# Routing and placing a batch's tokens ahead of the next batch's feed-forward input

## The edit

VectorE's `add_residual` is cut in two: the residual stays, and the moments and the centring become `centre`. In a batch's turn VectorE now routes batch b-1 directly behind the residual of batch b, centres batch b, places batch b-1, and then does the feed-forward input, relu and RMS norm. On TensorE the transposes of batch b+2 and the logits come ahead of the value product, and `sim` comes behind `prefix`. On ScalarE `hT_of` comes ahead of `v_evac`.

```diff
@@ -522,21 +522,21 @@
                 o_of(b)
                 if b >= 1:
                     tp_xn(b - 1)
-                if b + 1 < B:
-                    v_of(b + 1)
+                if b + 2 < B:
+                    tp_x(b + 2)
                 if b == 1:
                     pe.wait_ge(wT_ready, 4)
                 if b >= 1:
                     logits_of(b - 1)
-                if b + 2 < B:
-                    tp_x(b + 2)
                 if b + 1 < B:
-                    sim(b + 1)
+                    v_of(b + 1)
                 else:
                     pe.wait_ge(sh_loaded, 48)
                     shared_up(0)
                 if b >= 1:
                     prefix(b - 1)
+                if b + 1 < B:
+                    sim(b + 1)
                 if b + 2 < B:
                     g_of(b + 2)
 
@@ -702,6 +702,8 @@
                 js = slice(NT * b, NT * b + NT)
                 dve.wait_ge(gated_done, b + 1)
                 dve.tensor_tensor(res[:, js, :], res[:, js, :], gated[:, :, :], ALU.add).then_inc(res_done, 1)
+
+            def centre(b):
                 dve.wait_ge(res_done, b + 1)
                 stats(b, res, bn2, mv2, ln2)
                 if b:
@@ -853,14 +855,15 @@
             for b in range(B):
                 gate_attention(b)
                 add_residual(b)
-                ffn_input(b)
                 if b >= 1:
                     route(b - 1)
+                centre(b)
+                if b >= 1:
+                    place(b - 1)
+                ffn_input(b)
                 if b + 1 < B:
                     relu(b + 1)
                 rms_norm(b)
-                if b >= 1:
-                    place(b - 1)
             route(B - 1)
             place(B - 1)
 
@@ -1036,11 +1039,11 @@
                     g_evac(b + 1)
                 if b >= 1:
                     xnT_evac(b - 1)
+                if b + 2 < B:
+                    hT_of(b + 2)
                 if b + 1 < B:
                     v_evac(b + 1)
                 ln2_root(b)
-                if b + 2 < B:
-                    hT_of(b + 2)
                 squares_of(b)
                 rms_root(b)
 
```

## The program it belongs to

```python
h = _layernorm(x) * (1 + ca) + sa
x = x + ga * attention(h)                       # windowed, square of relu in place of softmax
h = _layernorm(x) * (1 + cb) + sb
xn = _rmsnorm(h, norm_w)                        # residual of the feed-forward part is h
scores = softmax(xn @ gate_w.T)                 # 32 experts
topk_w, topk_ids = top_k(scores, 4)             # weights then divided by their sum
pos = rank of the (token, choice) pair among the pairs of its expert, in order of tokens
buf[expert, pos] = xn[token]                    # 128 * 2 slots each, later ones dropped
eo = (silu(buf @ w13_gate) * (buf @ w13_up)) @ w2
routed[token] += eo[expert, pos] * topk_w
x = x + gb * (h + routed + shared_expert(xn))
```

## Baseline

| what | us |
|---|---|
| time, median of 3 runs (lowest to highest) | 193.2 (192.83 to 193.54) |
| time of the profiled execution | 192.98 |
| its span in the trace | 191.3 |
| busy in the span: TensorE | 154.1 |
| VectorE | 118.5 |
| GpSimd | 82.1 |
| ScalarE | 68.2 |
| scatters of rows to slots (L1137), 32, busy | 32.7 |

### One profiled run, no edit

One profiled execution on the slowest core, in us unless ns is written; L12 is line 12 of the kernel. 1 busy time (PEld: TensorE's weight loads), 2 busy tenths in 40 slices (PEclk: granted clock), 3 DMA queues, 4 the chain that ended last, 5 costly groups with the idle time before them and its releaser, 6 DMA issues.

```text
span 191.3 us, 3428 instructions
## 1 busy us (share of the span) xinstructions
PE 154.1 (81%) x819; PEld 127.3 (67%) x820; DVE 118.5 (62%) x399; ACT 68.2 (36%) x153; POOL 82.1 (43%) x99
## 2 busy tenths in 40 slices
PE   7699999969569719800499998999899889994992
PEld 5254788858448618600399977998799778783781
DVE  6224689698999694960116746676567766711695
ACT  3314345453423400400254533454444577701110
POOL 7000000002778777774004747667676764740000
PEclk9999999999975966995569999999999999999699
DMA  5999499999972323222736899999999994218982
GB/s 172 386 384 424 149 273 422 424 409 338 363 276 95 112 89 113 89 109 85 234 91 181 256 339 271 368 330 291 296 312 339 313 340 148 84 63 309 410 297 86
DMA packets 31400, 48.15 MB, mean 252 GB/s; under 512 B 3935, under 2 KB 26245, under 8 KB 30352
## 3 DMA queue, kind: packets, MB, share of 16 engines
q1 hardware_dynamic: 27032, 37.74, 58.5%
q0 software_dynamic: 3792, 8.53, 12.1%
q10 hardware_dynamic: 552, 1.58, 2.1%
HBM read 29.59 MB, written 20.20 MB: 260 GB/s over the span
## 4 chain that ended last, share of the span: by engine, by line
PE 41%; DVE 21%; DMA 12%; issue 11%; POOL 8%; ACT 4%; POOLq 1%; DVEq 0%; SPq 0%; ACTq 0%
PE bank L597 15%; PE bank L608 8%; POOL slots L1137 7%; DMA contrib<-sb_eo,sb_back_i 6%; PE bank L583 5%; PE bank L471 3%; DMA sb_contrib<-contrib 3%; PE bank L370 2%; DVE sb_bn L664 2%; PE bank L655 2%; DVE sb_res L962 2%; DVE sb_contrib L952 1%; DMA sb_xin<-slots 1%; DVE sb_gated L697 1%; DVE sb_res L704 1%
## 5 line engine op out<-in xcount | busy, mean ns | idle before, releaser
L1215 POOL DMA_INDIRECT contrib<-sb_eo,sb_back_i x47 | 46.0, 979 | 35.6 <-DVE sb_back_i L908 18.7
L1137 POOL DMA_INDIRECT slots<-sb_rows,sb_slot_i x32 | 32.7, 1023 | 51.4 <-DVE sb_slot_i L787 41.9
L597 PE MATMUL bank<-sb_xT,sb_w_sb 128*128 128x128 f32 (+3 forms) x256 | 40.5, 303 | 3.1 <-issue 1.1
L597 PEld LDWEIGHTS bank<-sb_xT,sb_w_sb 128*128 128x128 f32 x256 | 35.7, 199 | 5.1 <-issue 4.7
L1065 ACT ACTIVATE sb_xT<-bank 128x512 f32<-128x512 f32 x32 | 19.1, 597 | 30.7 <-PE bank L583 30.5
L608 PE MATMUL bank<-sb_w_sb,sb_act 128*128 128x256 f32 x94 | 26.1, 386 | 0.8 <-DVE sb_act L913 0.7
L583 PE MATMUL bank<-sb_ident,sb_xin 128*128 128x128 f32 x94 | 16.5, 289 | 12.4 <-DMA sb_xin<-slots 12.4
L583 PEld LDWEIGHTS bank<-sb_ident,sb_xin 128*128 128x128 f32 x94 | 12.8, 150 | 15.9 <-issue 13.3
L913 DVE TENSOR_TENSOR sb_act<-sb_g_act,bank 128x256 f32<-128x256 f32 x32 | 13.5, 421 | 14.9 <-ACT sb_g_act L1070 12.8
L918 DVE COPY sb_eo<-bank 128x512 f32<-128x512 f32 x32 | 21.8, 680 | 0.0
L1070 ACT ACTIVATE sb_g_act<-bank 128x256 f32<-128x256 f32 x32 | 12.2, 381 | 16.8 <-PE bank L597 16.5
(11 more groups left out here) (145 smaller groups left out, 233.2 us busy)
## 6 DMA issues: line engine op xcount, KB each, us to landing
slots<-sb_contrib SPq DMA_DIRECT2D x8, 1056.0 KB, 11.8
sb_w_sb<-in_L_ffn_w_dram SPq DMA_DIRECT2D x32, 256.0 KB
sb_xin<-slots SPq DMA_DIRECT2D x16, 264.0 KB
sb_w_sb<-in_L_ffn_w_dram SPq DMA_DIRECT2D x32, 128.0 KB
sb_contrib<-contrib SPq DMA_DIRECT2D x8, 512.0 KB, 7.4
sb_xin<-slots SPq DMA_DIRECT2D x16, 132.0 KB
sb_modB<-mod_rows SPq DMA_DIRECT2D x4, 512.0 KB, 11.4
sb_res<-in_L_attn_x_dram SPq DMA_DIRECT2D x4, 256.0 KB, 9.4
```

Source lines behind the costliest of these rows:

```text
L597: mm = pe.matmul(two((b_q, b_k)[u % 2])[:, i, 0:width], w13_sb[:, u, k, i * I:(i + 1) * I], xT[:, u % 2, k, 0:width], start=(k == 0), stop ...
L1137: pool.indirect_dma_start(slots_dram, bass.IndirectOffsetOnAxis(ap=slot_i[:, j, k:k + 1], axis=0), rows[:, j, :], None, bounds_check=E * C ...
L1215: pool.indirect_dma_start(contrib_dram, bass.IndirectOffsetOnAxis(ap=back_i[:, r, h:h + 1], axis=0), eo[:, r, h, :], None, bounds_check=la ...
```

## A guess before measuring

VectorE was taken to pace the batches and GpSimd's 32 scatters to hold up the rest; the early start lost in a hole, batch 2's scatters 1.5 us later, gave +1.5 us: 194.7 us, range 193.1 to 196.0.

## Timing with the edit

Slower: a run takes 2.8% more time than it did.

The change made the kernel slower: 197.44 us (median of 4 runs, 196.54 to 198.42) against 193.01 us for the kernel before, ratio 1.028, 95% interval 1.022 to 1.034. Some executions were disturbed and took longer: ratios and differences of times leave them out, medians do not, and of the traces of the first and third experiment, which are of such executions, only the stretch from batch 0's gate to the last scatter is read. Batch 0's gate itself (VectorE's first multiplication of the attention output by its gate) starts up to 1.7 us apart from trace to trace, so places in the traces are counted from it.

A forecast was written before the change was run, and what follows sets the result against it.

The forecast's parts named there:

- the early start: GpSimd's scatters: batch 0's addresses about 1.8 us sooner, 43.6 us for about 45.4, lost again in a hole.
- place had been hidden behind the attention output: VectorE's place, hidden while TensorE made the attention output, now stands inside the loop: 1.5 us more per batch.
- the stream would stop at batch 2: GpSimd's seventeenth scatter, the first of batch 2, would wait and start at about 69.1 us, 1.5 us later.
- the two waits: VectorE's wait for the logits, an estimated 0.6 us, and the square's wait for ScalarE's second root, 0.6 us.
- the first turn: VectorE's loop from gate 1 to gate 2: estimated 2.0 us longer.
- From gate 3 to the addresses of batch 2: VectorE's stretch behind batch 3's gate: about 8.4 us instead of 9.3, giving the addresses at 68.5 us.
- the second turn: VectorE's loop from gate 2 to gate 3: estimated 2.4 us longer, batch 3's gate falling from 55.73 to about 60.1.
- prediction's sum: Whole kernel: the early start is lost in a hole and the total comes to +1.5 us.
- 16 scatters behind it as before: GpSimd's stream behind batch 2's first scatter: 16 scatters follow as before, so its 1.5 us delay is the total.

The follow-up runs named there:

- the first and third experiment: First: place alone moved behind relu in the changed kernel, 194.6 us, ratio 1.014. Third: place alone moved ahead of relu in the kernel before, 194.3 us, ratio 1.013.

## Looking back

### Why the prediction was right in direction and wrong in size

**The main cause.** The change put work and waits into the loop that runs from one attention gate (VectorE's multiplication that takes a batch's attention output; gate 0 is batch 0's) to the next, and so the slot addresses fell behind GpSimd's scatters, on whose last one the experts' rows wait. Counted from batch 0's gate, the first scatter came 1.6 us sooner, but the first of batch 2 came 3.3 us later (42.30 against 39.02) behind a hole in the stream, 3.79 us of idle time ended by the addresses, and the last one 4.2 us later (63.17 against 59.00). The rest of the kernel took as long as before (97.90 against 98.10 us). With `place` (the computing of the addresses) moved back behind relu, and TensorE kept at full clock by matmuls that nobody reads (idle matmuls), the holes ahead of batches 2 and 3 were gone and the kernel took 1.0% longer than the kernel before (194.19 us), where the changed kernel beside it took 2.3% longer (197.83 us).

**Right: the early start is real and is lost.** The prediction put batch 0's addresses 1.8 us sooner; 1.6 were measured. It said that place had been hidden behind the attention output, would enter the loop, and that the stream would stop at batch 2. It did. It stopped for 1.34 us ahead of batch 1 too, which the prediction did not have; the longer stop behind it covers that one.

**Right: the two waits and the first turn.** It put 0.6 us on VectorE's wait for the logits (0.78 measured) and 0.6 on ScalarE's square of relu, which must wait for the root of the RMS norm (the square began 1.07 us behind relu's start where it had been 0.59: 0.5). The turn from gate 1 to gate 2 was to grow by 2.0 us; it grew by 2.1, from 9.90 to 12.01. With place moved behind relu alone, that turn fell to 10.63, and both waits stayed. From gate 3 to the addresses of batch 2 it said 8.4 us; 8.44 were measured, in part by luck, since the wait for the logits in it was 1.20 us behind slow transposes; with the clock kept up the same stretch took 8.13.

**Wrong: the second turn.** The turn from gate 2 to gate 3 was to grow by 2.4 us and grew by 3.8, from 9.89 to 13.70. The prediction's sum kept TensorE's matmuls at a fixed price. But TensorE now stood idle for 4.38 us ahead of this attention output (in the kernel before, 2.16 and 1.16 us with five short matmuls between them), and the output then ran at a granted 0.53 of its clock: 2.85 us from first matmul to gate, against 1.60 one turn earlier. With idle matmuls in the gap the output ran at 1.00 and the turn took 12.44: the lower clock is 1.26 of the 1.4 us that the prediction missed here. In a second trace of the changed kernel the clock fell later in the output and the turn took 13.19, so the size varies. The trace of the kernel before had shown the fall, in the third group of the same output (0.94 us against 0.59 for the second). The Trainium skill, "TensorE: Matmul & The Clock Gate", section "Part 1: The HAM clock gate (the "warmup" mystery)", says that the array's clock is halved to 1.2 GHz when it has been idle and returns to 2.4 GHz when it is kept busy; the 0.53 and 0.50 behind idle stretches here, and the 1.00 with them filled, agree.

**Wrong: "16 scatters behind it as before".** The prediction let the stream run on without a hole behind batch 2's first scatter. But batch 3's addresses were late too: its transposes and logits came later with the loop and ran at 0.50 of the clock behind another idle stretch, and the stream stopped for 1.17 us, 0.87 more than its usual 0.30. With the idle matmuls alone that hole was gone, and with place moved back alone as well. The hole adds 0.5 us, since the scatters ahead of it ran closer than before, and the last eight took 0.4 us longer in all (9.57 against 9.19): 3.3 + 0.5 + 0.4 = 4.2, where the prediction's sum had 1.5.

**How it divides.** Place is the larger loop term: moving it back behind relu took 1.4 of the 2.1 us by which the first turn had grown, and the other 0.7 is what the two waits and the new orders, which stayed, left in it. With place moved back, the last scatter came 2.9 us sooner than in the changed kernel (60.30 against 63.17); with the idle matmuls alone, 3.0 and 3.2 us sooner in two trials. The two shares overlap, since a shorter loop also leaves less idle time. In time the idle matmuls alone showed no gain in the first trial (ratio 1.028, as the changed kernel) and took the ratio from 1.023 to 1.018 with overlapping intervals in the second, so their share is shown by the traces, not by the times. With both, 1.0% (0.4 to 1.6) remains, and what it is stays open beyond the 0.6 us by which the last scatter is late. The two waits and the new orders of TensorE and ScalarE were not undone one by one.

### What to carry to other kernels

Before bringing forward what feeds a stream, see which piece of it has least in hand: here the first addresses came sooner, but those of batch 2 had only some 1.8 us to spare (ready at 65.05 us for the scatter at 67.63, and a scatter that waits starts 0.80 us behind its addresses) and came 5.1 us later behind batch 0's gate. Work that sits in a neighbour engine's shadow is free; moved ahead of the step that the loop waits for, 1.5 us of it cost 1.4 in one turn here. When a loop gets longer, its matmuls may not keep their price (1.60 us became 2.85 here): look at the granted clock behind each idle stretch that the change makes.

### What the runs showed of the hardware

The fall of the clock did not follow the length of one idle stretch alone. Behind 2.45 us without a matmul the attention output of batch 2 ran at full speed (0.70, 0.59 and 0.59 us for its three groups). Behind the same 4.38 us that of batch 3 ran slow from its first group in one trace of the changed kernel (1.11, 1.06, 1.06) and only from its second in another (0.70, 0.92, 1.06), and the logits behind it took 1.08 us in the first and 1.91 in the second. With place moved behind relu the idle stretch ahead of that output was 2.99 us, and it was slow too (0.98, 1.06, 1.06).

A low clock did not cost time everywhere: the kernel before ran 6.6 us at 0.52, from 55.4 us on, while VectorE, which sets the pace there, was busy for 6.23 of them.

GpSimd resumed 0.80 us after the last address operation ended (70.92 to 71.72, and 57.10 to 57.90 one batch earlier), against 0.30 us between scatters that wait for nothing: each restart of the stream cost 0.5 us here.
